# Weighted sums of two steps issued together, in an attention and expert layer

## The chip, the core and the metric

The kernel runs on one core of a Trainium2 chip. A core has five engines with queues of their own: TensorE (PE; PEld is its weight load), VectorE (DVE), ScalarE (ACT), GpSimd (POOL) and SyncE (SP), which here only issues transfers. They meet at semaphores. TensorE writes to PSUM, eight banks of 512 four-byte columns on 128 partitions; VectorE and ScalarE read them. The metric is the device time of one execution in microseconds.

## The reference

One layer on X, 1024 rows of 256, in float32: a layer norm, then the sum of X, causal attention with 16 heads of 16, and the expert with the highest router probability of 8.

```python
xn = _layernorm(x)
# attention
Q = (xn @ Wq.T + bq).reshape(B, S, H, d_head) * scale     # scale = d_head ** -0.25
K = (xn @ Wk.T + bk).reshape(B, S, H, d_head) * scale
V = (xn @ Wv.T + bv).reshape(B, S, H, d_head)
scores = where(causal, einsum('bqhd,bkhd->bhqk', Q, K), -inf)
out = einsum('bhqk,bkhd->bqhd', softmax(scores), V).reshape(B, S, D) @ Wo.T + bo
# experts
probs = softmax(x_flat @ Wr.T + br)                       # x_flat: xn, 8 experts
h = einsum('nd,erd->ner', x_flat, A)                      # rank 64
y = einsum('ner,eor->neo', h, B) / 64
sel = y[argmax(probs)] * max(probs)
return x + out + sel
```

## The kernel before, in words

**Precision.** Keys and queries are cut into three bfloat16 parts each, and a score is one product over 96 rows (six pairs of parts of 16), with 2 rows more for the row maximum. For that the parts go to a scratch in DRAM and come back as stacks of 96 rows (`to_scratch` L509, `to_stack` L522). There are eight pieces of keys and queries, `("kq", 0)` to `("kq", 7)`, of 128 columns and 512 rows each; pieces 0 to 3 are made ahead of the attention, 4 to 7 in between. A piece is a product in PSUM (`kq_part` L923), two ScalarE activations from it (`full` in float32, L610, and the first part in bfloat16, L612) and three VectorE instructions (`cut` L719: `rest` = full - part 0; part 1; part 2).

**Units and steps.** The attention runs over 8 units of 4 heads and 512 queries; a unit has 4 or 8 steps of one key block of 128, 48 steps in all: steps 0 to 3 and 4 to 7 (units 0, 1), 8 to 39 (units 2 to 5, eight each), 40 to 43 and 44 to 47 (units 6, 7). The last four steps of a unit lie on the diagonal and are 512, 384, 256 and 128 queries wide. Four kinds of work belong to a unit:

- *Maxima* (`mx` L958, `maximum` L783): score products into two banks by turns, 192 in all, each reduced by VectorE. A unit's 16 or 32 must be done before its first step. The maxima are then transposed (`m_turn` L986), copied by ScalarE (L619) and sent by SP into the queries' stack (L532).
- *Scores* of a step (`st`, `scores` L1026): two halves of two heads, each half with PSUM of its own, which it may write again once the exponential of the step before in the same half is done. ScalarE makes the exponentials (L669, two per step) into `prob`, a ring of `NP` = 3 buffers; on the diagonal GpSimd zeroes the hidden part (L581).
- *Products of weights and values* of a step (`pv`, `weigh` L1041): the four heads side by side on four strips of 32 columns of the array, in float32, which is two passes of four matmuls. They are issued `LAG` = 2 steps behind the scores, one step's at a time.
- At a unit's end its sums are copied (L654), transposed (`acc_turn` L996), divided (L814) and, for two units at a time, projected (`hT` L1004, `project` L1013).

**Late work.** Beside pieces 4 to 7 of keys and queries, this is the experts': `h` (six matmuls, L770 on VectorE), `ht` (four transposes) and `y` (four matmuls in two passes, L780 on VectorE), eight of each. They share one bank, `misc`, with the transposes.

**Order.** A planner in the kernel (L115 to L254) writes the order of TensorE's jobs: it keeps an estimated clock per engine, puts scores and products step by step, and lets `between` (L195) fill the time before each with maxima and late work that its estimates say could start. The orders of VectorE, ScalarE and SP (L261 to L329) follow from TensorE's. Each engine then runs its list with waits.

## Time and profile before

| | |
|---|---|
| runs | 221.81 and 226.41 us, median 224.11 |
| profiled execution | 221.76 us |
| its span, first to last instruction | 220.0 us |
| PE busy | 190.9 us, 87% |
| DVE busy | 153.5 us, 70% |
| ACT busy | 107.2 us, 49% |
| POOL busy | 32.2 us, 15% |
| mean granted TensorE clock | 0.983 of 2.4 GHz |

Busy shares are means over the span; the stages of the program differ, and what bounds one is read from that stage. A wait is put down to what ended it. Matmuls overlap in their pipeline, so the time one takes on TensorE is read from its start to the next one's start, not from its length.

### The profile page before, as it was taken

The numbers are of one execution on the slowest core, as the hardware profiler recorded it, in microseconds if no ns is written. First come the engines' busy times: TensorE is split into PE (matmuls) and PEld (weight loads), VectorE is DVE, ScalarE is ACT, GpSimd is POOL, SyncE is SP. The second block draws the span as 40 slices with busy tenths as digits, with TensorE's granted clock in tenths as the row PEclk, the third lists the DMA queues.
The fourth block names the chain that finished last, engine by engine and source line by source line (L and its number), as shares of the span: only waits on it lengthen the run. The fifth ranks groups of instructions, "written<-read, shape, count | busy, mean of one in ns | idle before, by whom it ended". The sixth has DMA issues, their size and how long they took to land.

```text
span 220.0 us, 3485 instructions
## 1 busy us (share of the span) xinstructions
PE 190.9 (87%) x1204; PEld 99.5 (45%) x1204; DVE 153.5 (70%) x459; ACT 107.2 (49%) x159; POOL 32.2 (15%) x62
## 2 busy tenths in 40 slices
PE   0486998776998988889999999999999999999953
PEld 0355796434553534434435542355344332564522
DVE  2678679996687689888787789877987877002222
ACT  0437464022544731019654567529555787475730
POOL 8129000000021120000013000210012101312310
PEclk9999999997699999999999999999999999999999
DMA  5691899958386360000000000000000000000202
GB/s 189 211 226 37 293 244 314 248 175 246 88 231 145 146 146 0 0 1 3 0 0 1 5 1 0 0 4 0 0 3 3 0 6 0 1 3 0 77 22 95
DMA packets 18275, 17.41 MB, mean 79 GB/s; under 512 B 3562, under 2 KB 17202, under 8 KB 18258
## 3 DMA queue, kind: packets, MB, share of 16 engines
q1 hardware_dynamic: 18258, 17.19, 27.6%
q8 instruction: 10, 0.16, 0.3%
q14 instruction: 7, 0.06, 0.1%
HBM read 9.71 MB, written 7.34 MB: 78 GB/s over the span
## 4 chain that ended last, share of the span: by engine, by line
PE 69%; DVE 18%; issue 4%; DMA 4%; ACT 2%; SPq 1%; POOLq 0%; POOL 0%; DVEq 0%
PE bank L1051 15%; PE bank L967 15%; PE st L1037 13%; DVE masked L794 6%; PE bank L856 6%; PE bank L951 6%; PE st L856 5%; PE bank L1022 3%; DVE pm L792 2%; DMA bias_q<-in_L_attn_bq 2%; PE st L862 2%; DMA q_stack<-mrow 2%; PE bank L1000 2%; DVE xnT L717 1%; PE bank L862 1%
## 5 line engine op out<-in xcount | busy, mean ns | idle before, releaser
L669 ACT ACTIVATE prob<-st 128x1024 f32<-128x1024 f32 (+3 forms) x96 | 73.6, 812 | 45.9 <-PE st L1037 45.8
L794 DVE CUSTOM_DVE_ANT_0 masked<-bank,causal 128x128 bf16<-128x128 f32 (+3 forms) x128 | 60.1, 485 | 9.9 <-PE bank L967 9.4
L967 PE MATMUL bank<-k_stack,q_stack 96*128 96x512 bf16 (+3 forms) x192 | 55.8, 337 | 9.0 <-DVE pm L794 5.7
L792 DVE TENSOR_REDUCE pm<-bank 128x1 f32<-128x512 f32 x64 | 44.1, 689 | 14.4 <-PE bank L967 13.6
L581 POOL TENSOR_SCALAR_AFFINE_SELECT prob<-prob 128x512 f32<-128x512 f32 x32 | 20.3, 635 | 168.3 <-ACT prob L669 168.3
L1037 PE MATMUL st<-q_stack,k_stack 98*128 98x512 bf16 (+3 forms) x192 | 43.3, 331 | 0.8 <-DMA q_stack<-mrow 0.8
L967 PEld LDWEIGHTS bank<-k_stack,q_stack 96*128 96x128 bf16 x192 | 16.2, 98 | 54.9 <-DVE pm L794 34.5
L1051 PE MATMUL bank<-prob,v_aug 128*32 128x512 f32 (+3 forms) x384 | 40.7, 498 | 0.2 <-POOL prob L581 0.2
L1037 PEld LDWEIGHTS st<-q_stack,k_stack 98*128 98x128 bf16 x192 | 17.3, 99 | 11.0 <-issue 1.5
L951 PE MATMUL bank<-b_T,hmT 128*128 128x256 f32 x64 | 17.0, 387 | 0.0
L856 PE MATMUL bank<-a_T,xnT 128*128 128x512 f32 x48 | 15.4, 440 | 0.0
L1051 PEld LDWEIGHTS bank<-prob,v_aug 128*32 128x32 f32 x384 | 7.7, 108 | 14.0 <-issue 12.0
L951 PEld LDWEIGHTS bank<-b_T,hmT 128*128 128x128 f32 x64 | 11.3, 190 | 3.2 <-ACT mrow L619 0.8
L592 ACT COPY hmT<-bank 128x512 f32<-128x512 f32 x8 | 4.8, 596 | 15.5 <-PE bank L862 15.5
L780 DVE SCALAR_TENSOR_TENSOR x_sb<-bank,wgt,x_sb 128x256 f32<-128x256 f32 x8 | 3.9, 482 | 10.9 <-PE bank L951 10.9
L833 DVE TENSOR_TENSOR x_sb<-bank,x_sb 128x512 f32<-128x512 f32 x8 | 5.5, 691 | 8.0 <-PE bank L1022 7.9
L794 DVE DVE_READ_ACCUMULATOR2_ANT pm<- 128x1 f32 x128 | 10.6, 83 | 0.0
L862 PE MATMUL st<-ident,prob 128*128 128x128 f32 x32 | 5.5, 313 | 5.4 <-DMA prob<-in_L_attn_Wk 5.4
L856 PEld LDWEIGHTS bank<-a_T,xnT 128*128 128x128 f32 x48 | 8.6, 193 | 2.5 <-issue 0.7
L1022 PE MATMUL bank<-wo_T,headsT 128*128 128x256 f32 x32 | 8.4, 391 | 0.8 <-ACT headsT L660 0.8
L619 ACT COPY mrow<-bank 8x512 bf16<-8x512 bf16 x8 | 4.6, 572 | 9.3 <-PE bank L992 9.3
L723 DVE TENSOR_TENSOR rest<-full,parts 128x512 f32<-128x512 f32 x8 | 6.0, 745 | 4.0 <-ACT parts L612 4.0
(98 smaller groups left out, 172.3 us busy)
## 6 DMA issues: line engine op xcount, KB each, us to landing
stack_scratch<-parts SPq DMA_DIRECT2D x8, 384.0 KB, 3.5
k_stack<-stack_scratch SPq DMA_DIRECT2D x4, 768.0 KB, 5.7
q_stack<-stack_scratch SPq DMA_DIRECT2D x4, 768.0 KB, 6.4
stack_scratch<-parts SPq DMA_DIRECT2D x8, 256.0 KB, 3.6
x_sb<-in_L_attn_X SPq DMA_DIRECT2D x2, 512.0 KB, 4.5
stack_scratch<-parts SPq DMA_DIRECT2D x8, 128.0 KB, 4.3
out_dram<-x_sb SPq DMA_DIRECT2D x4, 256.0 KB, 2.2
prob<-in_L_ffn_A SPq DMA_DIRECT2D x1, 512.0 KB, 7.1
```

The lines of the kernel that those rows point to most:

```text
L581: nc.gpsimd.affine_select(out=seen, in_=seen, compare_op=ALU.is_ge, fill=0.0, base=0, pattern=[[0, G], [1, P]], channel_multiplier=-1)\
L669: nc.scalar.activation(prob[:, s % NP, 2 * hp:2 * hp + 2, 0:w], st[hp][:, :, 0:w], ACT.Exp)\
L723: link(nc.vector.tensor_tensor(rest[:, i % 2, :], full[:, i % 2, :], slot[:, 0, :], ALU.subtract))
L792: nc.vector.reduce_max(pm[:, u % 2, 0, h, b:b + 1], src[:, 0:w], AX.X).then_inc(mx_taken, 1)
L794: nc.vector.tensor_tensor_reduce(out=masked[:, i % 2, 0:w], in0=src[:, 0:w], in1=causal[:, HALF - w:HALF], scale=1.0, scalar=LOW, op0=ALU. ...
L856: last = nc.tensor.matmul(dst, stationary(a, k), moving(b, k), start=n == 0, stop=n == len(terms) - 1)
L862: last = nc.tensor.transpose(dst[:, k * n:k * n + n], src, ident[0:n, 0:n])
L951: last = nc.tensor.matmul(bank_of(at_fill[f])[:, 0:D], hmT[:, t % 2, q, :], b_T[:, q, :], start=q == 0, stop=q == ERC - 1)
L967: nc.tensor.matmul(mx_bank[i % 2][:, 0:w], stack["q"][0:KR, hh, qb * P:(qb + 1) * P], stack["k"][0:KR, hh, k0:k0 + w], start=True, stop=Tr ...
L1022: last = nc.tensor.matmul(out_bank(k)[:, b * D:(b + 1) * D], headsT[:, n % 2, q * P:(q + 1) * P], wo_T[:, c, :], start=True, stop=True)
L1037: last = nc.tensor.matmul(st[hp][:, h, 0:w], stack["k"][0:MR, hh, kb * P:(kb + 1) * P], stack["q"][0:MR, hh, q0:q0 + w], start=True, stop= ...
L1051: last = nc.tensor.matmul(acc_bank[h * VW:(h + 1) * VW, q0:HALF], v_aug[:, kb, g * G + h, :], prob[:, s % NP, h, 0:HALF - q0], start=kb == ...
```

## The change

1. The products of weights and values of steps s-3 and s-2 are issued together after the scores of each odd step s, with nothing between them; `NP` is 4.
2. To make room for the fourth buffer, `full` goes, `rest` keeps one buffer and the row of ones lies in `mrow`. A piece of keys or queries is now one ScalarE activation (part 0) and a VectorE instruction that takes the product from PSUM, adds the bias and subtracts part 0; the bank is free when that is done. The scale goes into the weights' two halves. The bias is still the scaled one.
3. A late piece's cut must come before the next use of `misc`, whatever that is, so `cut_now` stands ahead of transposes and outputs too. The planner's costs for a piece are lowered.

```diff
--- before.py
+++ after.py
@@ -44,8 +44,7 @@
     KR = PARTS * DH
     MR = KR + 2
     VW = 32
-    NP = 3
-    LAG = 2
+    NP = 4
 
 
     units = [(0, 0), (1, 0), (0, 1), (1, 1), (2, 1), (3, 1), (2, 0), (3, 0)]
@@ -89,7 +88,7 @@
               ("y", 3), ("h", 6), ("ht", 5), ("y", 4), ("ht", 6), ("h", 7), ("y", 5), ("ht", 7), ("y", 6),
               ("y", 7)]
     SPLIT = ("wk", "wq", "wv", "x", "at")
-    reader = {"wk": "dve", "wq": "dve", "x": "dve", "kq": "act", "wr": "act", "lt": "act", "lg": "dve", "wv": "dve",
+    reader = {"wk": "dve", "wq": "dve", "x": "dve", "kq": "dve", "wr": "act", "lt": "act", "lg": "dve", "wv": "dve",
               "at": "dve", "v": "dve", "bt": "act", "wo": "act", "h": "dve", "ht": "act", "y": "dve"}
 
     def read_by(i):
@@ -183,14 +182,14 @@
             length = {"kq": 1290 // n_parts, "v": 1290, "h": 1290 // PARTS_OF["h"], "ht": 220, "y": 1720 // PARTS_OF["y"], "lt": 1100}.get(kind, 220)
             end = engine("pe", 0, length) + 70
             if kind in SPLIT or kind == "kq":
-                end = engine("act", end, 1150 if kind == "kq" else 480)
+                end = engine("act", end, 600 if kind == "kq" else 480)
                 end = engine("dve", 0 if kind == "kq" and i > 3 else end, 1800 if kind == "kq" else 600)
                 if kind == "kq":
                     stack_at[i] = end + 6000
             else:
                 end = engine(reader[kind], end, 600 if reader[kind] == "dve" else 480)
             if at_fill[k[0]] >= N_PRE:
-                now["misc"] = end - (1800 if kind == "kq" else 0)
+                now["misc"] = end - (1100 if kind == "kq" else 0)
 
     def between(start=None, by=0):
 
@@ -243,13 +242,14 @@
                     put("mx", (len(taken),))
         by = n_late * max(0, LATE_TO - s) // LATE_TO
         work = [("st", (s, 0)), ("st", (s, 1))] if s < NS else []
-        if LAG <= s < NS + LAG:
-            work.append(("pv", (s - LAG,)))
+        if s % 2 and 3 <= s < NS + 2:
+            work += [("pv", (s - 3,)), ("pv", (s - 2,))]
         if s in turn_at:
             work.append(("turn", (turn_at[s],)))
         work += [("hT", (n,)) for n in hT_at.get(s, [])] + [("out", (n,)) for n in out_at.get(s, [])]
         for what, k in work:
-            between(lambda: start_of(what, k), by)
+            if what != "pv" or k[0] % 2 == 0:
+                between(lambda: start_of(what, k), by)
             put(what, k)
     assert len(taken) == len(mx_tiles) and not late
 
@@ -272,6 +272,9 @@
             dma_jobs.append(("get", gets_due.pop(0)))
 
     for w, k in pe_jobs:
+        if cuts_due and (w in ("m", "turn", "hT", "out") or (w == "part" and k[1] == 0)):
+            cut_now(cuts_due.pop())
+            get_all_but(1)
         if w == "fill":
             what, i = k[0]
             if cuts_due:
@@ -315,7 +318,7 @@
                 act_jobs.append(("high", k[0]))
                 if k[0] == ("wq", 0):
                     act_jobs.append(("std", 1))
-            elif reader[k[0][0]] == "act":
+            elif reader[k[0][0]] == "act" or k[0][0] == "kq":
                 act_jobs.append(("fill", k[0]))
             if k[0] == ("v", 2):
                 act_jobs.append(("exp_router", 0))
@@ -368,12 +371,10 @@
         stats = sb("stats", [P, T, 6])
         mv = sb("mv", [P, T, 2])
         eps = sb("eps", [P, 1])
-        ones_row = sb("ones_row", [MR - KR, S], BF16)
         std = sb("std", [P, T])
         rstd = sb("rstd", [P, T])
         nmr = sb("nmr", [P, T])
-        full = sb("full", [P, 2, HALF])
-        rest = sb("rest", [P, 2, HALF])
+        rest = sb("rest", [P, HALF])
         NPT = 3
         parts = sb("parts", [P, NPT, 3, HALF], BF16)
         stack = {"k": sb("k_stack", [P, H, S], BF16), "q": sb("q_stack", [P, H, S], BF16)}
@@ -387,6 +388,7 @@
         pm = sb("pm", [P, 2, 2, G, HB])
         mpart = sb("mpart", [P, 2, HB, 2, G], BF16)
         mrow = sb("mrow", [2 * G, 2, HALF], BF16)
+        ones_row = mrow[0:MR - KR].rearrange("p u n -> p (u n)")
         rsum = sb("rsum", [P, HB, G])
         lg = sb("lg", [P, T, E])
         ex = sb("ex", [P, T, E])
@@ -502,7 +504,7 @@
                 sp.dma_start(b_raw[:, a], B[:, a * P:(a + 1) * P, :].rearrange("e p r -> p e r"))\
                   .then_inc(l_w["b"], 16)
             sp.wait_ge(s_ones, 1)
-            sp.dma_start(stack["k"][KR:MR, :, :], ones_row[:].unsqueeze(1).broadcast_to([MR - KR, H, S]))\
+            sp.dma_start(stack["k"][KR:MR, :, :], ones_row.unsqueeze(1).broadcast_to([MR - KR, H, S]))\
               .then_inc(s_kone, 16)
             sp.dma_start(w_raw["wo"], Wo.rearrange("(a p) c -> p a c", p=P)).then_inc(l_w["wo"], 16)
 
@@ -551,7 +553,7 @@
             pool.wait_ge(s_ident0, 1)
             nc.gpsimd.affine_select(out=ident[:], in_=ident[:], compare_op=ALU.not_equal, fill=1.0, base=0,
                                     pattern=[[-1, P]], channel_multiplier=1).then_inc(s_ident, 1)
-            nc.gpsimd.memset(ones_row[:], 1.0).then_inc(s_ones, 1)
+            nc.gpsimd.memset(ones_row, 1.0).then_inc(s_ones, 1)
             nc.gpsimd.memset(causal[:], 0.0).then_inc(s_const0, 1)
             pool.wait_ge(s_ident, 1)
             nc.gpsimd.tensor_copy(ident_bf[:], ident[:]).then_inc(s_ident, 1)
@@ -603,17 +605,15 @@
                 src = take(("kq", i))
                 if i == 0:
                     act.wait_ge(s_bias, 1)
-                if i >= 2:
-                    act.wait_ge(s_parts, i - 1)
                 if i >= NPT:
                     act.wait_ge(s_scr[i - NPT], 48)
-                nc.scalar.activation(full[:, i % 2, :], src, ACT.Identity, bias=half_bias[w][:, c:c + 1],
-                                     scale=SCALE)
                 nc.scalar.activation(parts[:, i % NPT, 0, :], src, ACT.Identity,
-                                     bias=half_bias[w][:, c:c + 1], scale=SCALE).then_inc(read_act, 1)
+                                     bias=half_bias[w][:, c:c + 1]).then_inc(s_part1, 1)
 
             def maximum_rows(u):
                 act.wait_ge(m_turned, u + 1)
+                if u == 0:
+                    act.wait_ge(s_kone, 16)
                 if u >= 2:
                     act.wait_ge(m_there[u - 2], 32)
                 nc.scalar.copy(mrow[:, u % 2, :], misc[0:2 * G, 0:HALF // 2].bitcast(BF16)).then_inc(m_row, 1)
@@ -638,7 +638,10 @@
                     copy_fill(f, hmT[:, i % 2].rearrange("p c n -> p (c n)"))
 
             def high_half(f):
-                nc.scalar.copy(halves(f)[0], take(f)).then_inc(s_high, 1)
+                if f[0] in ("wk", "wq"):
+                    nc.scalar.mul(halves(f)[0], take(f), SCALE).then_inc(s_high, 1)
+                else:
+                    nc.scalar.copy(halves(f)[0], take(f)).then_inc(s_high, 1)
 
             def router_exp(_):
                 act.wait_ge(s_lm, 1)
@@ -714,15 +717,24 @@
             def low_half(f):
                 high, low = halves(f)
                 dve.wait_ge(s_high, split_fills.index(f) + 1)
-                nc.vector.tensor_tensor(low, take(f), high.bitcast(F32), ALU.subtract).then_inc(read_dve, 1)
+                if f[0] in ("wk", "wq"):
+                    nc.vector.scalar_tensor_tensor(low, take(f), SCALE, high.bitcast(F32), ALU.mult, ALU.subtract)\
+                      .then_inc(read_dve, 1)
+                else:
+                    nc.vector.tensor_tensor(low, take(f), high.bitcast(F32), ALU.subtract).then_inc(read_dve, 1)
 
             def cut(i):
 
                 slot = parts[:, i % NPT]
-                dve.wait_ge(read_act, read_by(at_fill[("kq", i)])[1])
-                link(nc.vector.tensor_tensor(rest[:, i % 2, :], full[:, i % 2, :], slot[:, 0, :], ALU.subtract))
-                link(nc.vector.tensor_copy(slot[:, 1, :], rest[:, i % 2, :]))
-                nc.vector.tensor_tensor(slot[:, 2, :], rest[:, i % 2, :], slot[:, 1, :], ALU.subtract)\
+                w, c, j = kq_items[i]
+                dve.wait_ge(s_part1, i + 1)
+                if i >= 1:
+                    dve.wait_ge(s_parts, i)
+                nc.vector.scalar_tensor_tensor(rest[:], take(("kq", i)), half_bias[w][:, c:c + 1], slot[:, 0, :],
+                                               ALU.add, ALU.subtract).then_inc(read_dve, 1)
+                dve.wait_ge(read_dve, read_by(at_fill[("kq", i)])[1])
+                link(nc.vector.tensor_copy(slot[:, 1, :], rest[:]))
+                nc.vector.tensor_tensor(slot[:, 2, :], rest[:], slot[:, 1, :], ALU.subtract)\
                   .then_inc(s_parts, 1)
 
             def router_logits():
```

The planner's order moves with it. Names in the excerpts: `bank<-k_stack,q_stack` is a tile of maxima, `st<-q_stack,k_stack` half of a step's scores (two matmuls; x4 is a step), `bank<-prob,v_aug` a product of weights and values (x4 is a step's), `bank<-ident,...` a transpose, `bank<-b_T,hmT` an output y, `bank<-wo_T,headsT` a projection.

TensorE, middle of unit 2 (steps 11 and 12), before and then changed:

```order
L1037 MATMUL st<-q_stack,k_stack 128x512 x2
L1051 MATMUL bank<-prob,v_aug 32x512 x4
L967 MATMUL bank<-k_stack,q_stack 128x512 x2
L1009 MATMUL bank<-ident,xn_sb 128x128 x4
L1037 MATMUL st<-q_stack,k_stack 128x512 x2
L967 MATMUL bank<-k_stack,q_stack 128x512
L1037 MATMUL st<-q_stack,k_stack 128x512 x2
L967 MATMUL bank<-k_stack,q_stack 128x512
L1051 MATMUL bank<-prob,v_aug 32x512 x4
L967 MATMUL bank<-k_stack,q_stack 128x512 x2
```

```order
L1049 MATMUL st<-q_stack,k_stack 128x512 x2
L979 MATMUL bank<-k_stack,q_stack 128x512 x2
L1049 MATMUL st<-q_stack,k_stack 128x512 x2
L1063 MATMUL bank<-prob,v_aug 32x512 x8
L979 MATMUL bank<-k_stack,q_stack 128x512 x2
L1021 MATMUL bank<-ident,xn_sb 128x128 x4
L1049 MATMUL st<-q_stack,k_stack 128x512 x2
L979 MATMUL bank<-k_stack,q_stack 128x512
L1049 MATMUL st<-q_stack,k_stack 128x512 x2
L979 MATMUL bank<-k_stack,q_stack 128x512
```

Two products of one step each became one row of eight; two tiles of maxima stand ahead of it and two behind.

SP, the rows of maxima of unit 1 (`q_stack<-mrow`) and piece 6 (`k_stack<-stack_scratch`, 768 KB), before and then changed:

```order
L519 DMA stack_scratch<-parts 128x512
L525 DMA k_stack<-stack_scratch 96x8x512
L532 DMA q_stack<-mrow 1x4x512 x2
L516 DMA stack_scratch<-parts 128x1536
L516 DMA stack_scratch<-parts 128x1024
```

```order
L521 DMA stack_scratch<-parts 128x512
L534 DMA q_stack<-mrow 1x4x512 x2
L527 DMA k_stack<-stack_scratch 96x8x512
L518 DMA stack_scratch<-parts 128x1536
L518 DMA stack_scratch<-parts 128x1024
```

The two rows of maxima moved ahead of the piece's large transfer.

TensorE, from step 39's scores to those of step 43, before and then changed:

```order
L1037 MATMUL st<-q_stack,k_stack 128x128 x4
L1051 MATMUL bank<-prob,v_aug 32x384 x4
L862 MATMUL bank<-ident,hm 128x128 x4
L1037 MATMUL st<-q_stack,k_stack 128x512 x4
L1051 MATMUL bank<-prob,v_aug 32x256 x4
L951 MATMUL bank<-b_T,hmT 128x256 x4
L1037 MATMUL st<-q_stack,k_stack 128x384 x4
L1051 MATMUL bank<-prob,v_aug 32x128 x4
L951 MATMUL bank<-b_T,hmT 128x256 x4
L1037 MATMUL st<-q_stack,k_stack 128x256 x4
L1051 MATMUL bank<-prob,v_aug 32x512 x4
L1000 MATMUL bank<-ident,early 128x128 x4
```

```order
L1049 MATMUL st<-q_stack,k_stack 128x128 x4
L1063 MATMUL bank<-prob,v_aug 32x512 x4
L1063 MATMUL bank<-prob,v_aug 32x384 x4
L1049 MATMUL st<-q_stack,k_stack 128x512 x4
L1049 MATMUL st<-q_stack,k_stack 128x384 x4
L1063 MATMUL bank<-prob,v_aug 32x256 x4
L1063 MATMUL bank<-prob,v_aug 32x128 x4
L1049 MATMUL st<-q_stack,k_stack 128x256 x4
L1012 MATMUL bank<-ident,early 128x128 x4
L1049 MATMUL st<-q_stack,k_stack 128x128 x4
```

The two outputs y that stood between these steps are gone from here; in the changed order the last two stand ahead of the scores of steps 37 and 39.

## Rows read from the trace of the kernel before

**Rows 1.** Windows: length; busy us (instructions) of PE, PEld, DVE, ACT, POOL; PEclk; DMA.
```profile
48.65:94.23 45.58, 38.84 (x211) 20.68 (x212) 36.05 (x110) 17.16 (x28) 5.08 (x8) 0.93 0.44 122
...
97.95:171.41 73.46, 72.34 (x474) 31.48 (x474) 59.70 (x173) 44.39 (x59) 7.38 (x12) 1.00 0.01 2
...
192.19:202.09 9.90, 9.90 (x74) 5.75 (x72) 1.65 (x4) 6.17 (x10) 2.53 (x5) 1.00 0.01 2
```

**Rows 2.** Timeline of ScalarE, first keys and queries: start, length, [idle before <-releaser].
```profile
16.14 0.69 ACT L610 ACTIVATE full<-st,half_bk 128x512 f32<-128x512 f32 x1 [2.89 <-PE st L856]
16.72 0.68 ACT L612 ACTIVATE parts<-st,half_bk 128x512 bf16<-128x512 f32 x1
```

**Rows 3.** Timeline of VectorE, first cuts.
```profile
17.43 1.13 DVE L723 TENSOR_TENSOR rest<-full,parts 128x512 f32<-128x512 f32 x1 [1.76 <-ACT parts L612]
...
20.50 1.27 DVE L717 TENSOR_TENSOR xnT<-st,xnT 128x512 fp32r<-128x512 f32 x2
21.70 0.70 DVE L723 TENSOR_TENSOR rest<-full,parts 128x512 f32<-128x512 f32 x1
```

**Rows 4.** Timeline of TensorE, third keys and queries part.
```profile
21.92 1.63 PE L856 MATMUL st<-xnT,wk_T 128*128 128x512 f32 x6 [1.90 <-DVE xnT L717]
```

**Rows 5.** Groups of instructions by line: busy us, mean ns, idle before.
```profile
L770 DVE TENSOR_TENSOR hm<-bank,onehot 128x512 f32<-128x512 f32 x8 | 5.5, 688 | 2.0 <-PE bank L856 1.8
...
L780 DVE SCALAR_TENSOR_TENSOR x_sb<-bank,wgt,x_sb 128x256 f32<-128x256 f32 x8 | 3.9, 482 | 10.9 <-PE bank L951 10.9
```

**Rows 6.** Timeline of TensorE, first scores of unit 1.
```profile
71.07 1.04 PE L1037 MATMUL st<-q_stack,k_stack 98*128 98x512 bf16 x4 [0.84 <-DMA q_stack<-mrow]
```

**Rows 7.** Chain of waits (h, four of six matmuls); timeline of TensorE (y, then step 41).
```profile
126.17 0.94 PE bank L856 x4
...
193.71 1.99 PE L951 MATMUL bank<-b_T,hmT 128*128 128x256 f32 x8
195.54 0.82 PE L1037 MATMUL st<-q_stack,k_stack 98*128 98x384 bf16 x4
```

**Rows 8.** Timeline of TensorE and chain of waits (0.78): products and their neighbours.
```profile
102.27 0.60 PE L1037 MATMUL st<-q_stack,k_stack 98*128 98x512 bf16 x2
102.71 0.60 PE L862 MATMUL bank<-ident,hm 128*128 128x128 f32 x4
...
106.87 0.60 PE L1037 MATMUL st<-q_stack,k_stack 98*128 98x512 bf16 x2
107.40 1.06 PE L1051 MATMUL bank<-prob,v_aug 128*32 128x512 f32 x8
...
200.89 0.78 PE bank L1051 x8
...
209.06 1.28 PE L1051 MATMUL bank<-prob,v_aug 128*32 128x384 f32 x16
...
209.73 0.61 PE L1051 MATMUL bank<-prob,v_aug 128*32 128x256 f32 x8
```

**Rows 9.** Timeline of all engines from step 44 on.
```profile
202.78 1.95 ACT L669 ACTIVATE prob<-st 128x1024 f32<-128x1024 f32 x2
...
204.59 0.81 PE L1037 MATMUL st<-q_stack,k_stack 98*128 98x384 bf16 x4
...
205.12 1.51 ACT L669 ACTIVATE prob<-st 128x768 f32<-128x768 f32 x2 [0.39 <-PE st L1037]
...
207.08 1.08 ACT L669 ACTIVATE prob<-st 128x512 f32<-128x512 f32 x2
...
210.56 0.42 PE L1051 MATMUL bank<-prob,v_aug 128*32 128x128 f32 x8 [0.22 <-POOL prob L581]
211.04 0.58 ACT L654 COPY early<-bank 128x512 f32<-128x512 f32 x1 [1.33 <-PE bank L1051]
...
211.77 0.63 PE L1000 MATMUL bank<-ident,early 128*128 128x128 f32 x4 [0.79 <-ACT early L654]
```

**Rows 10.** Timeline of VectorE, a maximum behind one product.
```profile
105.48 0.69 DVE L792 TENSOR_REDUCE pm<-bank 128x1 f32<-128x512 f32 x1 [0.75 <-PE bank L967]
```

## The prediction, made before the changed kernel ran

> **What bounds the kernel now.** I read the stage table first, cut where the program's own work changes hands [rows 1]. From 48.65 to 94.23 us (the end of unit 0's maxima to the transpose of unit 2's) VectorE is busy 36.05 of 45.58 us and TensorE 38.84 at a mean clock of 0.93: TensorE waits there for VectorE to empty the two banks of maxima, so VectorE sets the pace. From 97.95 (first scores of step 8) to 171.41 (first scores of step 32) TensorE is busy 72.34 of 73.46 us, VectorE 59.70 and ScalarE 44.39: TensorE sets the pace, and VectorE has 13.76 us to spare. From 192.19 to 202.09 (steps 40 to 43) TensorE is never idle; from 202.09 on, the chain of dependent waits decides. So a microsecond of TensorE is worth a microsecond after step 8, one of VectorE before it, and one of ScalarE only where nothing is left to put between two steps.
>
> The profiled execution took 221.76 us, 1.8 more than its span of 220.0. It is the faster of the two runs shown (221.81, 226.41); their median, 224.11, lies 2.35 above it. The sum is made on 221.76.
>
> **Part 1, keys and queries cut from PSUM.** One of the two activations goes. The first cut on VectorE waits for the second [rows 3], which starts 0.58 us after the first [rows 2]; now it can start that much sooner. Behind it on VectorE stand the low halves of x (20.50), and for those TensorE waits 1.90 us at 21.92 [rows 4]. From there the two run without a break into the maxima, so the gain is carried along: **-0.6**. What could take it back: the bank of part 0 is now held until the first cut ends (16.85 + 1.13 = 17.98 us), and the next keys and queries start at 17.96 as it is; 0.1 us at most, and not on that chain. The other cuts' gains on ScalarE are worth nothing: it is idle half of the time.
>
> The cut's first subtraction now reads PSUM. A subtraction of this width takes 0.70 us from SBUF [rows 3] and 688 ns from PSUM [rows 5], so nothing changes on VectorE. The Trainium skill, page "VectorE: DVE Perf Modes", section on the TRN2 errata, gives a PSUM source 120 cycles of fixed cost against 58 for SBUF; by that, eight cuts would cost an estimated 0.5 us more and the sum would end 0.5 higher. The rows do not show it, and they decide.
>
> The four late parts hold the shared bank longer, until VectorE has come to the cut instead of until ScalarE has copied. The first time it is about 1.1 us (39.2 instead of 38.1); what is queued behind on TensorE is an expert product. If nothing hid it, four times 1.1 would be 4.4 us; I take 0, because VectorE has maxima in both banks meanwhile, and keep the 4.4 within the upper end. The new wait of the first maximum row for the row of ones is for a transfer issued some 40 us earlier: nothing. The rows written into the queries' stack for unit 1 pass a 768 KB transfer on SP's queue (second excerpt). Before, they were issued behind it, and TensorE waited for them until 71.07, 0.84 us of it idle [rows 6]. That is in the stretch that VectorE paces, so it gives at most 0.8; it goes into the lower end.
>
> **Part 2, late work before step 8.** Counting the order, the same 76 of 192 maxima stand before step 8, but one expert product (h: six matmuls, one VectorE copy) and one expert output (y: eight passes, one VectorE update) fewer. VectorE loses 0.69 + 0.48 = 1.2 us of work there [rows 5], so step 8 comes **-1.2** sooner if VectorE idles as long as before (9.53 us). Unknown, and the widest bound: the new order might shorten or lengthen that idling by a third, 3 us either way. But the two pieces are owed in the stretch that TensorE paces: h is 6/4 of 0.94 = 1.4, y is 195.54 - 193.71 = 1.8 [rows 7]: **+3.2**.
>
> **Part 3, the pairs.** Going from full-array matmuls to the four column strips of a product of weights and values costs TensorE time, and so does coming back. Two score matmuls followed by a transpose take 102.71 - 102.27 = 0.44 us; followed by such a product 107.40 - 106.87 = 0.53 [rows 8]: 0.09 going in. A 384-wide product followed by other work takes 0.78; the one at 209.06, followed by another product, takes 209.73 - 209.06 = 0.67: 0.11 coming out. So each join of two products saves 0.20. The 48 products stand in 46 places now (the last three already run together) and in 23 afterwards. Of the 23 joins, 3 lie before step 8, where VectorE paces (0); 2 in steps 40 to 43 and 2 behind them are in the walk of part 4; 16 remain: **-3.2**. Bounds: 0, if VectorE or ScalarE takes the pace over, and -4.6 for all 23.
>
> **Part 4, the end.** The outputs y that stood between steps 40 and 43 move to before step 40 (third excerpt). What filled TensorE while ScalarE worked is gone, because the scores of a step wait for the exponentials of the step before in the same half. Walk, from the first scores of step 40 at 0: the scores take 0.43 for each half; an exponential starts 0.21 behind its two matmuls (205.12 - 204.59 - 0.32); the two of a step take 1.95 for 1024 elements, 1.51 for 768 and 1.08 for 512, and I give each the half of it; TensorE starts 0.14 after ScalarE ends (211.77 - 211.63) [rows 9]. Exponentials of step 40: 0.64 to 1.62 and to 2.59. Scores of step 41 at 1.76 and 2.73: TensorE idles 0.89 and 0.65. Its exponentials end at 3.35 and 4.10. A pair of products ends at 3.94; the second half of step 42's scores waits 0.09, to 4.24. ScalarE copies the sums (0.58, to 4.74) before step 42's exponentials, which end at 5.28 and 5.82. The transpose of the sums waits 0.43 for that copy, and the second half of step 43's scores 0.43 for the last of these. Idle: 0.89 + 0.65 + 0.09 + 0.43 + 0.43 = 2.5 us. TensorE's own work in steps 40 to 43 is 9.90 - 2 x 1.83 = 6.2 us [rows 1, 7]; the two joins take 0.4 from it. So these steps end 2.5 - 0.4 = **+2.1** later, by the work done. From step 44 the same walk puts the last product at 8.7 us, against 210.56 - 202.09 = 8.5 now, since three products instead of two stand between the last scores and it: **+0.25**. Bounds: 0 if the outputs, moved forward, fill idle time there; +3 if the copy comes later still.
>
> **Sum:** -0.6 - 1.2 + 3.2 - 3.2 + 2.1 + 0.25 = +0.55 us, so 222.3. The change's gain is real, and I expect it to be given back where late work was moved.
>
> **Rivals.**
> *The saving stays, and the first half shortens too: 217.2 us.* Scores of step 0 no longer have keys and queries part 6 ahead of them and can start some 3 us sooner; if VectorE's 9.53 us of idling drop by a third (-3), SP's reordering gives its 0.8 and steps 40 to 43 cost 0.8 instead of 2.1, the sum is 221.76 + 0.55 - 3 - 0.8 - 1.3 = 217.2. For it: the mean clock of 0.93 in that stretch, which falls where TensorE had been waiting. Against: the maxima there are the same 76, and VectorE has to do them all. Chance 0.27.
>
> *VectorE starves behind the pairs: 228.3 us, slower.* A 384-wide product holds TensorE for 0.78 us [rows 8], so a 512-wide one for 1.0, and after one of these VectorE waited 0.75 us for the next tile of maxima [rows 10]. A pair holds it 0.9 longer while VectorE still has only two banks, so it waits 1.65. From step 8 to 32 there are 12 pairs, 19.8 us of such waiting against the 13.76 it has: 6.0 us over, 222.3 + 6.0 = 228.3. The point from which it decides is 13.76 / 12 = 1.15 us of new waiting for each pair. For it: two banks only. Against: two tiles are queued right ahead of each pair and two right behind it (first excerpt), VectorE's other work falls into the gap, and the later products of a unit are narrower (384, 256, 128), so their pairs are short. Chance 0.13.
>
> *The clock halves a second time: 226 us.* In steps 40 to 43 TensorE would idle 2.5 of 8.3 us. In the stretch with the clock of 0.93 it was idle 6.74 of 45.58. If the clock fell to its lower level in the last 10 us, the roughly 4 us of matmuls on the chain there would take twice as long: +4. Chance 0.04.
>
> That the joins save nothing is part of the middle case: the only join shown is the one at 209.73, but its two products are of this very kind; without the saving the time is 222.3 + 3.2 = 225.5, which a measurement here can't tell from no change.
>
> **Numbers.** A measurement of this kernel tells about 2% from no change, 4.4 us. Faster by more than that: the first rival, 0.27. Slower: the second and third, 0.17. Within it: 0.56, and its likeliest time is 222.3. The range takes in the first rival's 217.2, the sum with no saving (225.5) and the clock's 226, and leaves out most of the starving case: 217.0 to 226.5.
>
> **What would show it.** Right: pairs of products with about 1.9 us from the first's start to the next matmul's; step 8 about 1.8 us sooner than 97.95; from step 8 to 32 still TensorE within 2 us of always busy; gaps before the scores of steps 41 and 43 that ScalarE ends. Wrong: TensorE waiting for maxima more than 3 us in all between steps 8 and 32 (starving); VectorE idle for less than 7 us before unit 2's transpose (the first rival); a granted clock under 1 after step 32; or the first cut starting no sooner than 17.4 us.

## The result: slower by 2.6%

The changed kernel takes 228.12 us (median of 11 runs, 226.86 to 231.86); the kernel before, measured beside it, 221.77 (221.52 to 226.41). Ratio 1.0262, 95% interval [1.0222, 1.0302]: **slower**, by 2.62% of 221.77, 5.8 us. The ratio leaves out executions more than 1.5% longer than the fastest of their kernel, so it is not quite that of the medians. The forecast was 222.3 in a range that ended at 226.5.

The profile shown is of an execution of 231.18 us, longer than the median because TensorE's clock was at half for 20.5 us before step 8. From step 8 to step 44, two other profiles agree with it within 0.03 us per stage: the same kernel's in e0 and, with TensorE at full clock up to there, that of e18, which has the same order in this part. Windows of it (length; busy us and instructions of PE, PEld, DVE, ACT, POOL; PEclk; DMA), from the third maximum to step 8, then steps 8 to 32, 32 to 40 and 40 to 44:

```profile
36.81:101.15 64.34, 52.74 (x251) 26.58 (x251) 48.91 (x153) 17.10 (x28) 5.07 (x8) 0.84 0.47 128
...
101.15:179.52 78.37, 75.86 (x487) 34.61 (x487) 60.27 (x175) 44.37 (x59) 7.61 (x12) 1.00 0.01 1
179.52:202.73 23.21, 22.78 (x157) 11.70 (x156) 13.70 (x54) 14.75 (x20) 2.54 (x4) 1.00 0.01 2
202.73:210.70 7.97, 6.46 (x61) 2.80 (x57) 0.68 (x2) 5.62 (x9) 2.54 (x4) 1.00 0.01 2
```

Beside [rows 1]: steps 8 to 32 took 73.46 us and now 78.37, at full clock in both; steps 40 to 43 took 9.90 and now 7.97, since two outputs y left them. Groups of steps 8 to 32 in the changed kernel (busy us, mean ns | idle before, and what ended it):

```profile
L804 DVE TENSOR_REDUCE pm<-bank 128x1 f32<-128x512 f32 x43 | 29.6, 689 | 13.7 <-PE bank L979 13.2
L979 PE MATMUL bank<-k_stack,q_stack 96*128 96x512 bf16 (+3 forms) x96 | 28.1, 339 | 1.3 <-DVE pm L804 0.7
L806 DVE CUSTOM_DVE_ANT_0 masked<-bank,causal 128x256 bf16<-128x256 f32 (+3 forms) x54 | 25.7, 484 | 3.9 <-PE bank L979 3.7
...
L1049 PEld LDWEIGHTS st<-q_stack,k_stack 98*128 98x128 bf16 x97 | 8.6, 98 | 6.4 <-ACT prob L672 1.4 <-issue 0.5
```

VectorE waits longer for tiles (13.2 + 3.7 us) and TensorE waits longer too, for VectorE's banks and ScalarE's exponentials. TensorE's "idle before" understates this, because a matmul's row is longer than its turn: a tile of maxima is shown with 0.38 us, and the next can start 0.22 behind it, so the first 0.16 of a wait counts as busy. So I also counted by distance: the time from one matmul's start to the next one's, where the lower quartile for a kind, a width and what stands behind it, over the kernels compared, is its **work** and the rest is **waiting**. How matmuls are grouped for this moves the split by up to 1 us, so a tenth in the last column means little. Stages run from the first scores of a step to those of another:

| us | step 8 at | 8 to 32 | 32 to 40 | 40 to 44 | 44 to end | 8 to 40: work + waiting |
|---|---|---|---|---|---|---|
| before | 97.95 | 73.46 | 20.78 | 9.91 | 17.87 | 88.5 + 5.7 |
| changed | 101.15 | 78.37 | 23.21 | 7.97 | 17.99 | 91.3 + 10.3 |
| cuts alone (e1) | 95.62 | 73.48 | 20.79 | 9.91 | 20.11 | 88.5 + 5.7 |
| joined, old order (e2) | 101.03 | 77.67 | 21.38 | 10.00 | 17.99 | 84.6 + 14.4 |
| mostly single, spread (e15) | 98.42 | 70.26 | 18.23 | 9.73 | 22.40 | 85.0 + 3.5 |
| joined from 8, spread (e14) | 97.01 | 70.37 | 18.66 | 8.88 | 23.02 | 81.9 + 7.1 |

### The profile page after: what moved, and what is told of

It reads as the page before. It is cut to its first block, busy times and chain, and to the rows that moved or that the text cites. A ratio compares the mean times of both kernels' runs of the same rounds, so it can differ in the third digit from the quotient of the medians.

```text
span 228.7 us, 3483 instructions
## 1 busy us (share of the span) xinstructions
PE 195.8 (86%) x1204; PEld 103.6 (45%) x1204; DVE 153.7 (67%) x459; ACT 102.7 (45%) x151; POOL 31.8 (14%) x62
## 4 chain that ended last, share of the span: by engine, by line
PE 64%; DVE 21%; issue 5%; ACT 4%; DMA 3%; SPq 1%; ACTq 0%; DVEq 0%
PE bank L979 14%; PE bank L1063 13%; PE st L1049 10%; PE bank L868 7%; DVE masked L806 6%; PE bank L963 6%; PE st L868 5%; DVE pm L804 4%; PE bank L1034 3%; PE bank L874 2%; ACT prob L672 2%; DVE rest L733 2%; DMA x_sb<-in_L_attn_X 2%; PE bank L1012 1%; DVE x_sb L845 1%
## 5 line engine op out<-in xcount | busy, mean ns | idle before, releaser
L979 PE MATMUL bank<-k_stack,q_stack 96*128 96x512 bf16 (+3 forms) x192 | 59.0, 354 | 6.3 <-DVE pm L806 3.1
L1049 PE MATMUL st<-q_stack,k_stack 98*128 98x512 bf16 (+3 forms) x192 | 44.3, 328 | 4.8 <-DMA q_stack<-mrow 2.6
L979 PEld LDWEIGHTS bank<-k_stack,q_stack 96*128 96x128 bf16 x192 | 17.1, 100 | 49.2 <-DVE pm L806 28.0
L1063 PE MATMUL bank<-prob,v_aug 128*32 128x512 f32 (+3 forms) x384 | 35.8, 491 | 0.0
L868 PE MATMUL bank<-a_T,xnT 128*128 128x512 f32 x48 | 19.9, 524 | 3.1 <-DVE rest L733 2.7
L963 PE MATMUL bank<-b_T,hmT 128*128 128x256 f32 x64 | 18.0, 396 | 0.2 <-ACT hmT L594 0.2
L1063 PEld LDWEIGHTS bank<-prob,v_aug 128*32 128x32 f32 x384 | 10.5, 109 | 16.3 <-issue 11.7
L868 PEld LDWEIGHTS bank<-a_T,xnT 128*128 128x128 f32 x48 | 9.7, 224 | 5.4 <-DVE rest L733 3.1
L806 DVE DVE_READ_ACCUMULATOR2_ANT pm<- 128x1 f32 x128 | 10.7, 83 | 0.0
L826 DVE RECIPROCAL rsum<-bank 128x16 f32<-128x16 f32 x8 | 2.0, 255 | 10.6 <-PE bank L1012 10.6
```

What stands on the lines that cost most here:

```text
L806: nc.vector.tensor_tensor_reduce(out=masked[:, i % 2, 0:w], in0=src[:, 0:w], in1=causal[:, HALF - w:HALF], scale=1.0, scalar=LOW, op0=ALU. ...
L868: last = nc.tensor.matmul(dst, stationary(a, k), moving(b, k), start=n == 0, stop=n == len(terms) - 1)
L963: last = nc.tensor.matmul(bank_of(at_fill[f])[:, 0:D], hmT[:, t % 2, q, :], b_T[:, q, :], start=q == 0, stop=q == ERC - 1)
L979: nc.tensor.matmul(mx_bank[i % 2][:, 0:w], stack["q"][0:KR, hh, qb * P:(qb + 1) * P], stack["k"][0:KR, hh, k0:k0 + w], start=True, stop=Tr ...
L1049: last = nc.tensor.matmul(st[hp][:, h, 0:w], stack["k"][0:MR, hh, kb * P:(kb + 1) * P], stack["q"][0:MR, hh, q0:q0 + w], start=True, stop= ...
L1063: last = nc.tensor.matmul(acc_bank[h * VW:(h + 1) * VW, q0:HALF], v_aug[:, kb, g * G + h, :], prob[:, s % NP, h, 0:HALF - q0], start=kb == ...
```

## Experiment 1: the change in parts

*e0* is the changed kernel again. *e1* has the cuts from PSUM only, with TensorE's order of before row for row. *e2* adds `NP = 4` and, behind the planner, moves each even product down to its odd partner, nothing else. *e3* keeps before's order up to step 8 and has the planner's pairs from there.

```diff
+    joined = []
+    for job in pe_jobs:
+        if job[0] == "pv" and job[1][0] % 2 == 0:
+            continue
+        if job[0] == "pv":
+            joined.append(("pv", (job[1][0] - 1,)))
+        joined.append(job)
+    pe_jobs = joined
```

> The changed kernel as it is, measured beside the three below, and for a profile with the fewest stretches of half clock. It reached its step 8 (first scores) at 101.15 us, 3.2 later than before, and step 40 at 202.73, 10.5 later, in a profile with a mean clock of 0.952. If the additional stretches of half clock are the cause (theory CLOCK), a run with a clock of 0.975 or more has step 8 at 98 to 99 us and ends within 2 us of before. If the order is the cause (theory ORDER), or the cuts (theory CUTS), or the pairs (theory PAIRS), its time stays 3 us or more above before at any clock.

> Only part 1 of the change: keys and queries are cut from PSUM, the planner has its old costs, the products stand one by one at a lag of two steps with three buffers, and TensorE's order is that of before, row for row. CUTS (holding the shared bank until VectorE has come to the cut, and reading PSUM): the first half loses 3 us or more, time 224 to 226 against 221.8 before. ORDER and PAIRS: the cuts alone cost nothing or save the 0.6 us of the start, 221.0 to 222.3. CLOCK: more stretches of half clock than the one of before, and 1.5 us for each.

> The cuts, four buffers, and each even product moved down to stand right ahead of its odd partner; everything else stays in the order of before. PAIRS (two products at a stretch leave VectorE or ScalarE without work, so the joins give nothing or cost): 0 to 5 us above the kernel with the cuts alone, with TensorE waiting for maxima between steps 8 and 32 more than in that one. ORDER (joining is good, the planner's new order is bad): 2.5 to 3.5 us below the kernel with the cuts alone, so about 218.5 to 219.

> The cuts, TensorE's order of before up to step 8, and from step 8 on the planner's pairs as in the changed kernel, with the planner's old costs; so the work that the changed kernel owes at step 8 (one expert product, one expert output) isn't owed here. ORDER in the first half: step 8 comes at 97 to 98 us and the whole is 4 us or more below the changed kernel, 223 to 224 or less. PAIRS or the order after step 8: step 8 at 97 to 98, but steps 8 to 40 still take 98 us or more (before: 94.2), and the whole stays 2 us or more above before.

Measured: e0 225.55 to 232.55 us in four runs, its profile with step 8 at 98.09 and 8 to 40 in 101.60. That stretch is at full clock, so half clock is not what makes it 7.4 us longer than before's. e1 222.59, ratio 1.0055 [1.0004, 1.0106]. e2 230.01, ratio 1.0336 [1.0166, 1.0505]. e3 226.87, ratio 1.0271 [1.0218, 1.0324].

So the cuts cost next to nothing: e1's first half was not longer, and what it has over before is its tail (20.11 us against 17.87), in which its clock fell to half at 211.0. **Joining alone makes a loss of this size**: with every other instruction in the old order, e2 takes 127.04 us from step 8 to the end, before 122.01 and the changed kernel 127.54. Its whole time lies 7.4 us above e1's, but that is not all the joins: it reached step 0 4.0 us later, in the same order, with 13.1 us of half clock ahead of it against 4.8. My theory that joining is good and the new order alone to blame fell. e3 owes nothing at step 8 and still takes 101.58 us from 8 to 40, as the changed kernel does; that the two are equal is chance, as e3 has one output and one h less to do there and waits longer.

Where e2 loses it is seen at steps 20 and 21, TensorE's timeline (start, length, tile, what it waited for). First e1, then e2:

```profile
133.49 0.60 PE L1049 MATMUL st<-q_stack,k_stack 98*128 98x512 bf16 x2
133.92 0.38 PE L979 MATMUL bank<-k_stack,q_stack 96*128 96x512 bf16 x1
134.23 1.07 PE L1063 MATMUL bank<-prob,v_aug 128*32 128x512 f32 x8
135.23 0.60 PE L979 MATMUL bank<-k_stack,q_stack 96*128 96x512 bf16 x2
135.67 0.81 PE L1049 MATMUL st<-q_stack,k_stack 98*128 98x384 bf16 x4
136.42 0.39 PE L979 MATMUL bank<-k_stack,q_stack 96*128 96x512 bf16 x1
136.74 1.07 PE L1063 MATMUL bank<-prob,v_aug 128*32 128x512 f32 x8
```

```profile
140.62 0.60 PE L1058 MATMUL st<-q_stack,k_stack 98*128 98x512 bf16 x2
141.05 0.38 PE L988 MATMUL bank<-k_stack,q_stack 96*128 96x512 bf16 x1
141.60 0.39 PE L988 MATMUL bank<-k_stack,q_stack 96*128 96x512 bf16 x1 [0.17 <-DVE pm L815]
142.22 0.39 PE L988 MATMUL bank<-k_stack,q_stack 96*128 96x512 bf16 x1 [0.23 <-DVE pm L813]
142.45 0.81 PE L1058 MATMUL st<-q_stack,k_stack 98*128 98x384 bf16 x4
143.10 0.38 PE L988 MATMUL bank<-k_stack,q_stack 96*128 96x512 bf16 x1
143.41 1.92 PE L1072 MATMUL bank<-prob,v_aug 128*32 128x512 f32 x16
145.27 0.45 PE L988 MATMUL bank<-k_stack,q_stack 96*128 96x512 bf16 x2
```

In e1 the product at 134.23 is what TensorE does while VectorE reads the tiles. In e2 it is gone from this step: three tiles follow each other at 0.55 and 0.62 us, VectorE's pace, where 0.22 would do. The pair itself is cheaper, 145.27 - 143.41 = 1.86 us for two, where one alone takes 135.23 - 134.23 = 1.00. Over steps 8 to 40 the joins took 88.5 - 84.6 = 3.9 us of work away (0.24 for each of 16) and brought 14.4 - 5.7 = 8.7 us of waiting. Of the waits over 0.14 us behind maxima and scores, 30 of 31 stand in **even steps, the ones that lost their product** (10.7 us, against 2.0 in e1).

In the changed kernel the waiting is not so one-sided. Counted by distance, some 5.0 us stand in even steps (before: 3.0) and 4.9 in odd ones (before: 2.4). Half of the odd ones' lies ahead of the pair, where the emptied step before can still be the reason, as at step 23 (second line); the other half lies behind it, as at step 13 (first line), where an output of the projection waits until ScalarE has copied a row of maxima from the shared bank:

```profile
120.39 1.13 PE L1034 MATMUL bank<-wo_T,headsT 128*128 128x256 f32 x4 [0.29 <-ACT mrow L619]
...
149.52 0.45 PE L979 MATMUL bank<-k_stack,q_stack 96*128 96x512 bf16 x2 [0.33 <-DVE pm L804]
```

So emptied steps can explain at most some 3.5 of the 4.5 us by which waiting rose there: 2.0 in even steps, and 1.5 ahead of the pairs in odd ones. What the planner's order adds behind the pairs, no run parts.

## Experiment 2: which engine holds up the step

*e5* keeps the lateness but puts two maxima between the products. *e6* and *e7* have half of VectorE's reading, *e12* and *e13* half of ScalarE's exponentials, *e10* and *e11* a quarter of both, each without and with joins. *e9* joins only the narrow products.

```diff
-                    nc.vector.reduce_max(pm[:, u % 2, 0, h, b:b + 1], src[:, 0:w], AX.X).then_inc(mx_taken, 1)
+                    nc.vector.reduce_max(pm[:, u % 2, 0, h, b:b + 1], src[:, 0:w // 2], AX.X).then_inc(mx_taken, 1)
...
-                nc.scalar.activation(prob[:, s % NP, 2 * hp:2 * hp + 2, 0:w], st[hp][:, :, 0:w], ACT.Exp)\
+                nc.scalar.activation(prob[:, s % NP, 2 * hp:2 * hp + 2, 0:w // 2], st[hp][:, :, 0:w // 2], ACT.Exp)\
```

The first is of e6 and e7, where the masked tiles are halved alike, the second of e12 and e13. e5 and e9 change e2's loop: e5 inserts the even product ahead of the last two maxima, e9 joins only where the odd step is the last of a unit:

```diff
+            at = len(joined)
+            above = [n for n in range(len(joined)) if joined[n][0] == "mx"][-2:]
...
+            joined.insert(at, ("pv", (job[1][0] - 1,)))
...
+    narrow = [s for s in range(1, NS, 2) if steps[s][1] % HB == HB - 1 and diagonal[s]]
```

> The kernel with the products joined in before's order, but where two maxima stand at most a few rows above the pair, its first product stays ahead of them: the product is as late as in the joined kernel to within a step, has the same four buffers, and is mostly no longer joined. STARVING (two products without a tile of maxima between them leave VectorE idle): most of what joining cost comes back, 222 to 223.5, and VectorE's wait for tiles between steps 8 and 32 falls back from 12 us to about 6. LATENESS (that the product comes a step later holds up ScalarE's buffers or the sums): no better than the joined kernel, 226 or more.

> The kernel with the cuts alone, in which VectorE reads only the left half of each tile of maxima (and keys and queries are scaled down so that exponentials stay finite): its output is not the reference's. It is the base for the next one. All theories: far below before, 205 to 216, because the first half is paced by VectorE, and TensorE always busy from step 8 to 32.

> The same halved reading of maxima (output not the reference's) with the products joined in before's order. STARVING: with VectorE relieved, joining saves what the switches cost, 2 to 4 us below the same kernel without joins. If pairs cost for another reason (late sums, ScalarE's exponentials waiting for a buffer, TensorE itself), it stays 2 us or more above it.

> The cuts, four buffers, before's order, and only the last two products of each unit (256 and 128 wide, except in the last unit, where they run together already) joined: 7 joins instead of 23. STARVING: these two together hold TensorE for less than one 512-wide product, so VectorE keeps its tiles and the joins save 0.2 us each, 1.0 to 1.4 in all: 220.5 to 222 and no slower than the kernel with the cuts alone. If joining as such costs, some 7/23 of 5.8 us more than the cuts alone: 224 to 225.

> Cuts alone, but VectorE reads only a quarter of each tile of maxima and ScalarE computes only a quarter of each tile of exponentials (keys and queries scaled down, the rest of the buffers set once); its output is not the reference's. Base for the next: TensorE's work and order are those of before. From the first scores of step 8 to those of step 32 it should take 70 to 72 us (the kernel with half maxima took 70.97).

> The same relief of VectorE and ScalarE (output not the reference's), products joined in before's order, four buffers. WAITS (a step that got no product is too short for its own exponentials and maxima, so TensorE waits there for ScalarE and VectorE, which idle behind the pair): with both engines relieved the waits go and the switches' saving shows, 12 joins x 0.19 = 2.3 us less from step 8 to 32 than the same kernel without joins; TensorE's waits for maxima and exponentials together under 1 us. TENSORE (two products together are themselves dearer, or the fourth buffer costs): 3 us or more above it, as with VectorE alone relieved (+3.66).

> Cuts alone, ScalarE computes only half of each tile of exponentials, VectorE reads its tiles whole (output not the reference's). Base for the next: steps 8 to 32 take 72.5 to 73.5 us, since TensorE sets the pace there.

> ScalarE relieved as in the kernel before this one, VectorE not (output not the reference's), products joined in before's order. If VectorE alone made the pairs dear, steps 8 to 32 take 4 us or more longer than without joins, as in the unrelieved pair (77.66 against 73.48). If ScalarE alone did, 1 us or more shorter. If each does (WAITS), in between: 0 to 3 us longer, with TensorE's waits left at the tiles of maxima.

| relieved | 8 to 32 single | joined | joining adds | its waiting adds | time single, joined |
|---|---|---|---|---|---|
| nothing (e1, e2) | 73.48 | 77.67 | +4.2 | 6.9 | 222.59, 230.01 |
| VectorE half (e6, e7) | 70.98 | 74.62 | +3.6 | 6.3 | 217.53, 220.81 |
| ScalarE half (e12, e13) | 73.34 | 76.98 | +3.6 | 6.3 | 222.68, 227.17 |
| both, a quarter (e10, e11) | 70.87 | 71.35 | +0.5 | 3.2 | 218.43, 215.86 |

e5 took 231.17 us (8 to 32 in 78.10). Of its 32 products from step 8 to 40, 30 stand alone, and it is as slow: two products side by side, with no tile between them (the form that the forecast's slower rival had), are not the cause. But eight of its even steps are still without a product. By distance these wait 5.0 us, and the eight odd steps that hold two wait 0.6. The lateness itself and the fourth buffer, which e2 and e5 share, cost little, as e11 and e14, which have both, show below. e6 ended at 217.53 where I expected 205 to 216. e7 missed as well: with VectorE's reading halved, joining costs nearly as much, and part of the waiting is now for ScalarE, as its groups of steps 8 to 32 show:

```profile
L988 PE MATMUL bank<-k_stack,q_stack 96*128 96x384 bf16 (+3 forms) x97 | 26.9, 338 | 2.7 <-DVE pm L813 1.4 <-DVE pm L815 1.1
L1058 PE MATMUL st<-q_stack,k_stack 98*128 98x512 bf16 (+3 forms) x97 | 23.8, 340 | 1.1 <-ACT prob L681 1.1
...
L1058 PEld LDWEIGHTS st<-q_stack,k_stack 98*128 98x128 bf16 x97 | 8.3, 97 | 8.1 <-ACT prob L681 2.8 <-issue 0.2
```

e13's +3.6 lies between what my two theories said (0 to 3, and 4 or more). Only with both relieved does the cost nearly go; I expected 2.3 us of gain there and got +0.5, and most of what TensorE still waits for in e11 is VectorE, between one tile of maxima and the next. With the other at half its work, either engine still holds a step without a product. But one engine was relieved by half and both by three quarters: that it takes both, and not only more relief of one, is not shown. The whole times of e10 and e11 differ the other way, because e11 reached step 8 4.7 us sooner (93.66 against 98.36); why is open. e9's seven joins give 222.66 us, ratio 0.9999 [0.9939, 1.0059]: no gain, at 73.99 from 8 to 32, and neither of the two forecasts for it.

## Experiment 3: the same work, spread

*e14* joins all products from step 8 on, with four buffers (up to there they stand one by one, as in e1); from step 8 on its order puts single maxima between the halves of the scores, two ahead of a pair and two behind, and the experts' work and transposes mostly into the steps without a product. *e15* has its products mostly one by one (4 of the 16 joins of steps 8 to 40 remain) and is spread by the same rule. In the string that sets the order (e14's), S is half the scores of a step, P a product, m a maximum and o the next of the other work.

```diff
+    ORDER = (
+             "mmoSmSmmPPmmSomSmSmSmomSmSmommPPmSmmSmomPPmSmomSmSmomomSmSomommPPmSommomSmSmomSPPmSmomSmSmommPPm"
...
+    pe_jobs = pe_jobs[:at] + [lane[c].pop(0) for c in ORDER]
```

> All products joined in pairs with four buffers, order of before up to step 8; from there the same work in another order: maxima stand one by one between the two halves of the scores, two right ahead of a pair and two right behind, and the expert products, outputs and transposes go mostly to the steps without a product. UNEVEN STEPS: the waits that joining made go, and steps 8 to 40 take 94 us or less (joined in the old order 99.05, single 94.27), the whole 222 or less. If two products at a stretch are dear wherever the other work stands, 98 us or more and 226 or more.

> Cuts, three buffers, products mostly one by one, and from step 8 on an order in which the other work is spread by the same rule as in the joined one before. UNEVEN STEPS says of this one: steps 8 to 40 take 90 to 94 us, since before's order still has waits of 2 to 3 us there. If joining is worth its 0.2 us each once the work is spread, the joined one is 2 to 4 us shorter from 8 to 40 than this one; if not, the two are within 1.5 us.

e14 took 221.28 us, ratio 0.9947 [0.9889, 1.0005], e15 221.05, ratio 0.9956 [0.9914, 0.9998]. e14 is 8.7 us below e2, but only 6.1 of that are the order: from step 8 to the end it takes 120.92 us, e2 127.04 and before 122.01. The rest lies ahead of step 8, where e2 met 13.7 us of half clock and e14 3.4. Steps 8 to 40 fall from 99.05 to 89.03, under before's 94.24, though some of that is outputs and transposes pushed behind step 40: from there to the end it takes 3.9 us more than e2, in part at half clock. **Uneven steps** stand as the cause of e2's loss, and pairs are not dear in themselves. But joining gains nothing either: from step 8 to 40 e14 has 3.1 us less work than e15 and 3.6 more waiting, and e15, expected in 90 to 94 us there, took 88.49. That part of my expectation, 2 to 4 us in favour of the joined one, missed.

## Experiment 4: the clock

The remaining question was the half clock before step 8. Additional matmuls, whose result is overwritten or never read, fill places where TensorE waited. The list below is that of e8, e16 and e17, with 17 ahead of step 0 and 9 in the tail. The changed kernel waits in other places, so e18 has its own list, with 28 ahead of step 8 and the same 9.

```diff
+    WARM = {("mx", (2,)): 2, ("part", (("h", 0), 0)): 4, ("mx", (6,)): 3, ("mx", (12,)): 2, ("m", (0,)): 4,
+            ("fill", (("ht", 1),)): 2,
+            ("turn", (7,)): 3, ("hT", (3,)): 3, ("out", (6,)): 3}
...
+                    nc.tensor.matmul(to, xnT[0][:, 0, 0:P], xnT[0][:, 0, 0:HALF], start=True, stop=True)
```

> The kernel with the cuts alone and, in six places before step 0 and three in the tail where TensorE waits 0.6 to 1.05 us, two to four additional 512-wide matmuls whose result is overwritten or never read. CLOCK: no or one short stretch of half clock before the end instead of 6.8 us at 50 us and 9 us from 211 on, so 1.5 to 4 us below the kernel with the cuts alone: 216 to 220. If the half clock costs nothing there, the same time as that kernel, or up to 1 us more for the matmuls.

> The one before with the additional matmuls of the warm kernel in the same places. CLOCK: 1.5 to 4 us below the one without them; no effect: within 1 us. If both effects are real, this one is faster than before and than the changed kernel: 213 to 218.

> The kernel before with the additional matmuls of the warm kernels in the same places (six before step 0, three in the tail). CLOCK costs in before too: 1 to 3 us below before, clock 0.99 or more. The cuts are worth their 0.6 us at the same clock: 0 to 1.5 us above the kernel with the cuts and the additional matmuls (219.35).

> The changed kernel with additional matmuls in nine idle places up to step 4, two between steps 7 and 8, and three in the tail. If the order alone makes the changed kernel slower: 5 to 6 us above before with its additional matmuls, since steps 8 to 40 take 7.3 us more and 40 to 44 1.9 less whatever the clock. If the half clock made a good part of it: 3 to 4 us above it, and 223 or less.

| with the additional matmuls | us | ratio to before |
|---|---|---|
| before (e17) | 221.02 | 0.9859 [0.9802, 0.9916] |
| cuts alone (e8) | 219.35 | 0.9854 [0.9766, 0.9942] |
| mostly single, spread (e16) | 217.53 | 0.9823 [0.976, 0.9886] |
| changed (e18) | 224.95 | 1.0049 [1.0004, 1.0094] |

Windows from the third maximum to step 8, first e17's, then e18's:

```profile
38.19:98.92 60.73, 53.25 (x279) 28.66 (x280) 49.22 (x155) 19.13 (x32) 5.10 (x8) 0.97 0.48 132
```

```profile
35.83:93.88 58.05, 52.25 (x277) 26.98 (x277) 48.60 (x153) 16.84 (x27) 5.10 (x8) 1.00 0.50 137
```

With the clock up, that stretch takes 58.05 us in the changed kernel instead of 64.34, while steps 8 to 40 stay at 101.58. e17 and e18 ran side by side: the changed order is 224.95 - 221.02 = 3.9 us slower. From step 8 to the end it is 127.5 - 122.0 = 5.5 us longer by the profiles, so its first half is 1.6 us shorter. (The first figure is of medians and the second of single profiles, so the 1.6 is good to some tenths.) The forecasts for e18 were 5 to 6 us above e17 if the order alone were the cause, and 3 to 4 with a time of 223 or less if half clock made a good part: the distance is the second one's, the time is not. The rest of the 5.8 us, some 2, I put down to half clock that the changed kernel meets more of without them; this compares two sessions of measuring, so it is an estimate. The ratios of the table do not give it, since the executions of before that e17's and e18's are taken against were granted a clock of 0.957 to 0.992: against the two at 0.992, 222.2 and 222.4 us, e17 gains 0.6%, not 1.4%. e16, the fastest, is below before and the changed kernel.

## Why the prediction was wrong

- **Start and fewer pieces before step 8 (-0.6, -1.2): held** at equal clock, about 1.6 us together by e17 and e18. The first cut started at 16.95 us instead of 17.43 [rows 3]. In the profile shown, step 8 still came 3.2 us later than before, with 20.5 us of half clock ahead of it against 6.8.
- **PSUM as source (nothing): held.** Before, the subtraction from SBUF took 0.70 [rows 3]. Now, in the second line, it takes 0.75 from PSUM; the first line is the same instruction from PSUM with a constant in place of the bias:

```profile
15.08 0.68 DVE L721 SCALAR_TENSOR_TENSOR wq_T<-st,wq_T 128x512 fp32r<-128x512 f32 x1
16.95 0.75 DVE L733 SCALAR_TENSOR_TENSOR rest<-st,half_bk,parts 128x512 f32<-128x512 f32 x1 [1.18 <-ACT parts L610]
```

  So PSUM is not what costs the 0.05 more; it may be the column of the bias or the bfloat16 operand, which no run parts. All eight subtractions took 5.96 us before, one of them 1.13 [rows 3], and 5.98 now. The Trainium skill, page "VectorE: DVE Perf Modes", section on the TRN2 errata, has the fixed cost by which the prediction worked out an estimated 0.5; the 0.68 from PSUM, no longer than the 0.70 from SBUF, does not bear that price out, and the row that the forecast went by held.
- **Late work owed after step 8 (+3.2): held** as work: steps 8 to 40 hold one h and three y more, 1.4 + 5.2 us, of which two y come from steps 40 to 43.
- **The joins (-3.2): held as a saving of TensorE's time, and failed as a gain.** Work fell by 0.24 us for each join in e2 (0.20 forecast). The Trainium skill, page "TensorEngine Tiling (Array Packing)", section Key Properties, says that a change of tiling mode drains TensorE; e1 and e2 are in line with it, as a join saves one such change in and one out and 0.24 us with them, but no run shows that it is the drain. The step that failed is "16 remain: -3.2": it took the stretch to stay TensorE's, and kept the other case only as a bound ("0, if VectorE or ScalarE takes the pace over"). Waiting in steps 8 to 40 rose by 4.5 us in the changed kernel where the sum had 0, more than the 3.9 that e2's joins saved. The planner's order brings half of e2's new waiting, but leaves light steps, as step 30, behind which ScalarE ends the wait before both halves of step 31's scores:

```profile
172.69 0.28 PE L1049 MATMUL st<-q_stack,k_stack 98*128 98x128 bf16 x2 [0.21 <-ACT prob L672]
173.18 0.28 PE L1049 MATMUL st<-q_stack,k_stack 98*128 98x128 bf16 x2 [0.20 <-ACT prob L672]
```

- **Steps 40 to 43 and the end (+2.1, +0.25): held.** By distance, waiting in steps 40 to 43 rose by some 2 us (2.5 forecast), with ScalarE ending it ahead of step 41's scores, and the end is 0.1 longer:

```profile
204.45 0.50 PE L1049 MATMUL st<-q_stack,k_stack 98*128 98x384 bf16 x2 [0.68 <-ACT prob L672]
205.37 0.50 PE L1049 MATMUL st<-q_stack,k_stack 98*128 98x384 bf16 x2 [0.42 <-ACT prob L672]
```

- **The slower rival (228.3, 0.13)** has the time, but not the mechanism. It set a total of new waiting against VectorE's 13.76 us to spare and asked for 1.15 us per pair. VectorE's waits for tiles rose from 12.1 (9.5 + 2.6, the same in e1) to 16.9 us, 0.4 per pair, and the kernel was slower all the same. In e2, even steps waited while VectorE had time to spare behind the pairs; I added up the spare time of all steps as if it could be lent from one to the next.
- **The clock: in the wrong place.** I gave half clock a chance of 0.04 at steps 40 to 43, and there it stayed at 1.00. It came before step 8, where the sum had no term for it.

Added up at equal clock, e18 is 3.9 us above e17 where the sum had 0.55. By the forecast's terms, steps 8 to 40 would have taken 94.24 + 3.2 - 3.2 and 3.7 for the two outputs that move in from steps 40 to 43, 97.9 us; they took 101.58. That stretch alone is the miss: 4.5 us of waiting, less some 0.7 that the joins saved beyond the forecast. The clock, an estimated 2 us, came on top.

## What to carry to other kernels

When work is moved from one step to its neighbour on the busy engine, don't cover the effect with the other engines' total idle time: work out the lightened step by itself, against what VectorE and ScalarE need for their share of it through the buffers there are. A saving on the busiest engine that empties every second step was lost here (e2), and even with other work put into the emptied step it gained nothing over the same spreading without joins (e14 and e15). And compare the granted clock of each stage before explaining a difference.

## What the chip showed that I had not expected

A place where TensorE idles may cost more than its length, by what the clock does next. In the changed kernel TensorE was busy for 1.17 of the 3 us up to 39, and the clock's mean over the next 3 was 0.61; in before it was busy for 1.97 of the same 3 us and the clock stayed, though it was busy for only 1.65 of the next 3. Two cases like these give no rule. The changed kernel, then before:

```profile
36.00:39.00 3.00, 1.17 (x6) 0.38 (x4) 2.69 (x13) 0.69 (x1) 0.00 (x0) 1.00 0.98 282
39.00:42.00 3.00, 3.00 (x10) 1.55 (x11) 2.19 (x9) 0.00 (x0) 0.00 (x0) 0.61 0.96 215
```

```profile
36.00:39.00 3.00, 1.97 (x10) 1.24 (x9) 2.89 (x12) 1.26 (x2) 0.00 (x0) 1.00 0.74 250
39.00:42.00 3.00, 1.65 (x9) 0.83 (x7) 2.90 (x9) 0.00 (x0) 0.00 (x0) 1.00 1.04 261
```

With such places filled by matmuls that compute nothing, before took 221.02 us (e17), its runs at a clock of 0.992 to 1.0; the gain, 0.6% to 1.4% by which runs of before are taken, is below the 2% that a measurement here tells from no change. Which executions meet how much half clock I can't foresee: e1 and e2 have the same order up to step 2, and 6.8 and 13.7 us of it before step 8.
